# Causal mask of the transposed scores: from a TensorE product to a GpSimd select

## The chip, the cores and the metric

One core of one Trainium2 chip runs the whole program. The time is device microseconds from the start to the end of one execution. The runs shown are three executions of the kernel before, and one more execution was recorded by the hardware profiler.

## What is computed

Three blocks, each added to a residual stream of 512 tokens of width 512: an iterative slot attention over a context of 8192 rows (three iterations, each with a GRU step), a causal self-attention with 16 heads of width 32, and a mixture of six small experts. The change touches the self-attention alone:

```python
q = _rmsnorm(_rope(q), q_norm_w)
k = _rmsnorm(_rope(k), k_norm_w)
attn = jnp.einsum('bqhd,bkhd->bhqk', q, k) * scale
attn = jnp.where(causal[None, None], attn, -jnp.inf)
attn = jax.nn.softmax(attn, axis=-1)
out = jnp.einsum('bhqk,bkhd->bqhd', attn, v).reshape(B, T, C)
return out @ w_out.T
```

## The kernel before

Each engine has its own instruction stream, written out by hand. Streams meet only through counting semaphores: an instruction ends with `then_inc`, and another stream stops at `wait_ge` until the count is there. Within a stream everything runs in the order in which it is written.

Each head is computed twice. The plain scores (queries on partitions, `s_product`) serve only to find the row maxima. The transposed scores (keys on partitions, `st_product`) give the exponentials, and these are directly the operand of the value products. The steps of a head h, with the names in the code:

1. `s_product(h, k)` on TensorE, four row blocks k of 128 queries each, of 128 to 512 keys. The diagonal 128x128 block of each gets a second product of the identity and the mask, `maskb`, which adds -1e30 above the diagonal.
2. `s_maximum(h, k)` on VectorE (L1341), four reductions. The last one waits for `m_kept`, since its bank also holds the turned maxima of the head before.
3. `set_m(h)` on GpSimd (L637, L638, L641), three operations on four columns, which split the maxima in two float16 parts.
4. `turn_m(h)` on TensorE (L1757), four small transposes, and `keep_m(h)` on ScalarE (L906), which copies their result into rows of the query operand.
5. `st_product(h)` on TensorE: four key blocks b against the queries from b x 128 on (512, 384, 128 and 256 columns), in two groups. Here too each block is followed by a mask product over its first 128 columns. The maxima come in through the added rows, so the result is score minus maximum.
6. `exps(h, g)` on ScalarE (L902), two activations of 512 and 768 columns, which write the float32 tile `e32[h % 4]`.
7. `pv(pair, half)` on TensorE, for the heads 2 x pair and 2 x pair + 1 together: value products and row sums in float32, with four 32-column tiles of the array side by side. Half 0 takes the key blocks 0 and 3, half 1 the blocks 1 and 2.

TensorE's stream in iteration h is `st_product(h)`, the four `s_product(h + 2, k)`, `turn_m(h + 1)`, and from h = 2 on `pv(h // 2 - 1, h % 2)`. So in even iterations the first half of a pair is taken, in odd ones the second. After head 15 come both halves of the last pair and then the output products, 12 for each of four groups of heads (`attention_out`).

ScalarE's stream is `exps(h, 0)`, `exps(h, 1)`, `keep_m(h + 1)`. GpSimd's is:

```python
for h in range(H):
    if h + 2 < H:
        set_m(h + 2)
    if h >= 9 and h % 2 == 1:
        far_divide((h - 9) // 2)
    if h == H - 2:
        att_rest(0)
far_divide(FAR_PAIRS - 1)
att_rest(1)
att_rest(2)
```

Division by the row sums: for pairs 0 to 4 ("far" pairs) VectorE copies the pair out of PSUM, the sums go through DRAM and come back inverted and spread, and GpSimd multiplies (`far_divide`, L652). Pairs 5 to 7 are divided by VectorE, with a reciprocal (L1359) and a product (L1366) each. A group g of four heads is then split in a high half (`att_halves`, ScalarE, L912) and a low half (`att_rest`, GpSimd L657 for groups 0 to 2, VectorE L1371 for group 3). The two buffers `att32` are used by turns, so the product of pair 6 (L1366) waits until `att_rest(1)` has read the buffer. TensorE's output products of a group wait for both halves of it.

TensorE's matmuls are all issued in the helper at L1489. Their names in the profile tell them apart: `bm` are the mask products, `cx` and `pt` the query halves of heads 0 to 7 and 8 to 15, and `pn` with 128*32 or `h`, `qu`, `ones` with 128*32 the value products.

Of the kernel before, what the change touches and what calls it, by code (L numbers as in the profile page):

```python
# [23 lines left out]
ALU = mybir.AluOpType  # L24
# [3 lines left out]
P = 128  # L28
D = 512
C = D // P  # L30
K = 512
# [6 lines left out]
H = 16  # L38
# [44 lines left out]
P_AT = (0, 512, 1024, 896)  # L83
S_ROWS = (3, 2, 0, 1)
S_AT = {3: (0, 0), 2: (1, 0), 0: (1, 384), 1: (2, 0)}
FAR_PAIRS = H // 2 - 3
# [4 lines left out]
def slot_kernel(nc, x, ctx, wq, wk, wv, wi_t, wh_u, win_b, small, half, wqkv_t, wout_t, w1_t, w2,  # L91
                proj_t, out):
    stack = ExitStack()
    with stack:
# [3 lines left out]
        def sem(name):  # L98
            return stack.enter_context(nc.semaphore(name))
# [28 lines left out]
        identb, maskb = bm[:, 0:P], bm[:, P:2 * P]  # L128
# [9 lines left out]
        def region(at, n):  # L138
            return pn32[:, at:at + n]


        base = NT * D
# [3 lines left out]
        def take(n):  # L146
# [21 lines left out]
        sum_r = region(ATT_AT + 6 * GU, GU)  # L168
# [8 lines left out]
        ka = region(TAIL_W + 3 * TT * D, 2 * TT * D).bitcast(F16).rearrange("p (h t) -> p h t", t=K)  # L177
# [8 lines left out]
        e32 = (region(TAIL_W + 2 * TT * D, PCOLS), qu_flat.bitcast(F32)[:, 0:PCOLS], h32_flat[:, 0:PCOLS],  # L186
               region(TAIL_W + 5 * TT * D, PCOLS))
# [63 lines left out]
        def tail_src(k, g, j):  # L251
# [13 lines left out]
        st_mm, e_set, pv_mm, att_set, att_high, att_low = (  # L265
            sem(n) for n in ("st_mm", "e_set", "pv_mm", "att_set", "att_high", "att_low"))
# [13 lines left out]
        x32_set, hw_high, hw_low = sem("x32_set"), sem("hw_high"), sem("hw_low")  # L280
        head_sum = sem("head_sum")
        mask_set = sem("mask_set")
        att_rsum = sem("att_rsum")
        pair_kept, sums_inverted, far_set = sem("pair_kept"), sem("sums_inverted"), sem("far_set")
        sums_out = [sem(f"sums_out{n}") for n in range(2)]
        sums_in = [sem(f"sums_in{n}") for n in range(2)]
# [24 lines left out]
        PV_BANK = (ps[3], ps[7])  # L311
# [3 lines left out]
        def pv_rows(pair):  # L315
            at = 64 * (pair % 2)
            return slice(at, at + 64), slice(64 - at, P - at)
# [7 lines left out]
        def qa_rows(h, rows):  # L325
            return qa[h // 8][rows, h % 8]
# [190 lines left out]
        def _(pool):  # L517
# [16 lines left out]
            def iteration(it, first):  # L534
# [27 lines left out]
                if it == 1:  # L562
                    for first_g, last_g, k in PASSES:
                        def add_square(g, j):
# [15 lines left out]
                               pattern=[[-1, P]], channel_multiplier=1).then_inc(mask_set, 1)  # L580
# [50 lines left out]
            def set_m(h):  # L631
                nm = aw[:, 96 + 4 * (h % 2):100 + 4 * (h % 2)]
                scaled = aw[:, 104 + 4 * (h % 2):108 + 4 * (h % 2)]
                pool.wait_ge(s_max, 4 * h + 4)
                if h >= 12:
                    pool.wait_ge(far_set, (h - 10) // 2)
                pool.tensor_scalar(qm[:, h % 4, :, 0], nm, 1 / S_MAX, None, ALU.mult).then_inc(m_high, 1)  # L637
                pool.tensor_scalar(scaled, nm, 1 / S_MAX, None, ALU.mult).then_inc(m_scaled, 1)  # L638
                pool.wait_ge(m_high, h + 1)
                pool.wait_ge(m_scaled, h + 1)  # L640
                pool.tensor_tensor(qm[:, h % 4, :, 1], scaled, qm[:, h % 4, :, 0], ALU.subtract).then_inc(m_set, 1)  # L641

            def far_divide(pair):
                rows, _ = pv_rows(pair)
                pool.wait_ge(inverses_in[pair % 2], 32 * (pair // 2 + 1))
                pool.wait_ge(m_set, min(2 * pair + 12, H))
                if pair >= 1:
                    pool.wait_ge(far_set, pair)
                if pair >= 3:
                    pool.wait_ge(att_high, 1)  # L650
                    pool.wait_ge(att_low, 1)
                pool.tensor_tensor(att32[pair // 2 % 2][rows], pair32[pair][rows], inv_wide[rows], ALU.mult).then_inc(far_set, 1)  # L652

            def att_rest(g):
                pool.wait_ge(att_high, g + 1)
                pool.wait_ge(far_set, (2, FAR_PAIRS, FAR_PAIRS)[g])
                pool.tensor_tensor(att_t[:, g, :, 1], att32[g % 2].rearrange("p (i t) -> p i t", i=TT), att_t[:, g, :, 0],  # L657
                                   ALU.subtract).then_inc(att_low, 1)

            set_m(0)  # L660
            set_m(1)
            for h in range(H):
                if h + 2 < H:
                    set_m(h + 2)
                if h >= 9 and h % 2 == 1:
                    far_divide((h - 9) // 2)
                if h == H - 2:
# [4 lines that stand above are left out]
# [289 lines left out]
        def _(dve):  # L961
# [355 lines left out]
            for n in range(2 * TT):  # L1317
# [4 lines left out]
                o = (n % 2) * 64  # L1322
# [31 lines left out]
            def invert(pair):  # L1354
                rows, from_rows = pv_rows(pair)
                dve.wait_ge(pv_mm, pair + 1)
                if pair - 2 >= FAR_PAIRS:
                    dve.wait_ge(att_set, pair - 1 - FAR_PAIRS)
                dve.reciprocal(sum_r[rows], PV_BANK[pair % 2][from_rows, :]).then_inc(att_rsum, 1)  # L1359

            def divide(pair):
                rows, _ = pv_rows(pair)
                dve.wait_ge(att_rsum, pair + 1 - FAR_PAIRS)
                dve.wait_ge(att_high, pair // 2 - 1)
                dve.wait_ge(att_low, pair // 2 - 1)
                dve.tensor_tensor(att32[pair // 2 % 2][rows], PV_BANK[pair % 2][rows, :], sum_r[rows], ALU.mult)\  # L1366
                    .then_inc(att_set, 1)
# [19 lines left out]
            for pair in range(FAR_PAIRS, H // 2):  # L1387
                invert(pair)
                divide(pair)
# [97 lines left out]
        def _(pe):  # L1487
            def mm(o, w, r, start=True, stop=True, **kw):
                return pe.matmul(o, w, r, start=start, stop=stop, **kw)  # L1489

            def turn(o, i):
                return pe.transpose(o, i, ident)  # L1492
# [10 lines left out]
            for first_k, half_in in ((0, wqk_in), (C // 2, wqk_rest_in)):  # L1503
                pe.wait_ge(half_in, 32)
                for c in range(C):
                    for k in range(first_k, first_k + C // 2):
                        ins = mm(ps[c][:, :], wq_s[:, k, c * P:(c + 1) * P], wk_s[:, k, :], k == 0, k == C - 1)
# [17 lines left out]
            for c in range(C):  # L1525
                pe.wait_ge(wqk_kept, c + 1)
                for i in range(TT):
                    ins = turn(ps[c][:, i * P:(i + 1) * P], x_s[:, i, c * P:(c + 1) * P])
# [231 lines left out]
            def st_product(h):  # L1760
                pe.wait_ge(m_kept, h + 1)
                for g, blocks in enumerate(P_BLOCKS):
                    if h >= 1:
                        pe.wait_ge(e_set, 2 * (h - 1) + g + 1)
                    for b in blocks:
                        o = ps_all[:, P_AT[b]:P_AT[b] + K - b * P]
                        mm(o, ka[:, h, b * P:(b + 1) * P], qa_rows(h, slice(0, P))[:, b * P:K], True, False, skip_group_check=True)
                        ins = mm(o[:, 0:P], maskb, identb, False, True, skip_group_check=True)
                    ins.then_inc(st_mm, 1)

            def pv(pair, half):
                if pair == 0 and half == 0:
                    pe.wait_ge(v_set_act, 2)
                    pe.wait_ge(v_set_dve, 2)
                if half == 0:
                    pe.wait_ge(e_set, 4 * pair + 4)
                    if 2 <= pair < FAR_PAIRS + 2:
                        pe.wait_ge(pair_kept, pair - 1)
                    elif pair >= 2:
                        pe.wait_ge(att_set, pair - 1 - FAR_PAIRS)  # L1780
                for b in ((0, 3), (1, 2))[half]:
                    for part in range(2):
                        for k in range(2):
                            h = 2 * pair + k
                            at = (64 * (pair % 2 ^ part)) + k * HD
                            v = v32[:, b, h * HD:(h + 1) * HD] if part == 0 else ones[:, 0:HD]
                            ins = mm(PV_BANK[pair % 2][at:at + HD, b * P:K], v, e32[h % 4][:, P_AT[b]:P_AT[b] + K - b * P],
                                     b == 0, b == TT - 2, skip_group_check=True, tile_position=(0, at))
                if half == 1:
                    ins.then_inc(pv_mm, 1)  # L1790
# [21 lines left out]
            for h in range(H):  # L1812
                st_product(h)
                if h + 2 < H:
                    for k in range(4):
                        s_product(h + 2, k)
                if h + 1 < H:
                    turn_m(h + 1)
                if h >= 2:
                    pv(h // 2 - 1, h % 2)  # L1820
            pv(H // 2 - 1, 0)
            pv(H // 2 - 1, 1)
            pe.wait_ge(e_set, 2 * H)
            for g in range(HG):
# [52 lines left out]
            for i in range(TT):  # L1877
                ins = pe.transpose(ps[6][0:W3, :].bitcast(F16)[:, i * P:(i + 1) * P], w3[:, i], ident16)
# [68 lines left out]
```

## Time and profile before

| | |
|---|---|
| median of 3 runs | 1503.78 us (1502.76 to 1503.81) |
| the profiled execution | 1500.83 us |
| its span in the trace | 1499.0 us |
| start of the first and last exponentials (L902) | 1360.0 and 1405.9 us of the span |
| mask products, plain and transposed | 128, at 219 ns recorded each |
| busy over the span: TensorE, VectorE, ScalarE, GpSimd | 98%, 58%, 39%, 9% |

A matmul's recorded duration includes its way through the array. Neighbours overlap, so what one costs is read from start to start. An idle time in brackets stands ahead of the instruction, with what ended it.

### The profile page before, as it was taken

Reading aid. Unit: us, or ns where it says so; the run is one execution under the profiler, and the core shown is the slowest. Engines: PE = TensorE matmul, PEld = TensorE weight load, DVE = VectorE, ACT = ScalarE, POOL = GpSimd, SP = SyncE. Lnnn points to the kernel's source line nnn. Section 1 sums busy time; section 2 is a strip of 40 time slices with the busy share of each in tenths; the row PEclk is TensorE's granted clock in tenths of the full one; section 3 lists DMA queues with packets and bytes.
Section 4 is the critical chain, followed back from the end, with each engine's and each line's share of the span. In section 5 each row is a group of like instructions: output and inputs, shape, how many; then the busy total and the mean of one; then the engine's idle time right before and its main releaser. Section 6 shows DMA issues by size and latency. Waiting matters only on the chain.

```text
span 1499.0 us, 23503 instructions
## 1 busy us (share of the span) xinstructions
PE 1475.3 (98%) x7207; PEld 685.1 (46%) x7207; DVE 865.6 (58%) x1824; ACT 578.9 (39%) x1112; POOL 136.7 (9%) x284
## 2 busy tenths in 40 slices
PE   9999999999999999999999999999999999999999
PEld 5434444444444344444444443444444444445563
DVE  2487877777643555555554445666665555476743
ACT  1845454444322444443223223444443222157431
POOL 0111111111000000000000000000000002072400
PEclk9999999999999999999999999999999999999999
DMA  8276666655425233331112232333332122100000
GB/s 324 76 187 186 189 182 176 153 155 152 133 85 120 84 99 98 100 108 58 49 49 77 78 99 72 104 103 100 98 98 78 49 77 77 43 1 6 17 1 28
DMA packets 147395, 148.78 MB, mean 99 GB/s; under 512 B 84426, under 2 KB 84682, under 8 KB 147348
## 3 DMA queue, kind: packets, MB, share of 16 engines
q1 hardware_dynamic: 147076, 147.13, 33.8%
q0 software_dynamic: 272, 1.05, 0.2%
q8 instruction: 26, 0.43, 0.1%
q14 instruction: 21, 0.17, 0.0%
HBM read 106.16 MB, written 25.21 MB: 88 GB/s over the span
## 4 chain that ended last, share of the span: by engine, by line
PE 91%; DVE 5%; ACT 2%; issue 1%; POOL 1%; DMA 0%; DVEq 0%; SPq 0%; POOLq 0%; ACTq 0%
PE banks L1489 90%; PE banks L1723 1%; ACT qu L678 0%; POOL ea L620 0%; PE banks L1492 0%; DVE ea L1121 0%; DVE ea L1210 0%; DMA pn<-in_wk 0%; DVE rb L1093 0%; DVE hs L970 0%; DVE qu L1207 0%; DVE qu L1112 0%; PE banks L1757 0%; DVE pn L970 0%; DVE diag L1091 0%
## 5 line engine op out<-in xcount | busy, mean ns | idle before, releaser
L1489 PE MATMUL banks<-qu,pt 128*128 128x512 f16 x2304 | 529.4, 379 | 5.9 <-DVE qu L1112 3.4
L1489 PE MATMUL banks<-ah,pn 128*128 128x512 f16 x2304 | 528.8, 379 | 2.4 <-DVE ah L1141 2.3
L1489 PEld LDWEIGHTS banks<-qu,pt 128*128 128x128 f16 x2304 | 224.6, 98 | 280.4 <-DVE ea L1121 5.4
L1489 PEld LDWEIGHTS banks<-ah,pn 128*128 (+1 forms) x2304 | 223.2, 98 | 280.2 <-issue 14.9
L758 ACT ACTIVATE ea<-banks,st 128x512 f32<-128x512 f32 x192 | 149.2, 777 | 506.9 <-DVE st L1131 506.9
L1141 DVE SCALAR_TENSOR_TENSOR ah<-ea,st,ah 128x512 f16<-128x512 f32 x192 | 144.3, 752 | 151.7 <-ACT ah L763 151.7
L1129 DVE TENSOR_REDUCE st<-banks 128x1 f32<-128x512 f32 x192 | 132.6, 691 | 109.5 <-PE banks L1489 109.5
L1489 PE MATMUL banks<-pn 128*128 128x512 f16 (+4 forms) x720 | 182.7, 408 | 0.9 <-DMA pn<-in_wk 0.9
L763 ACT ACTIVATE ah<-ea,st 128x512 f16<-128x512 f32 x192 | 138.6, 722 | 81.6 <-DVE st L1139 81.6
L1144 DVE SCALAR_TENSOR_TENSOR acc<-ea,st,acc 128x512 f32<-128x512 f32 x192 | 143.2, 746 | 0.0
L1489 PE MATMUL banks<-hs,wr 128*128 128x512 f16 x576 | 129.2, 379 | 0.2
L1489 PEld LDWEIGHTS banks<-pn 128*128 128x128 f16 (+2 forms) x720 | 80.5, 115 | 82.6 <-issue 31.5
L1489 PE MATMUL banks<-qu,wr 128*128 128x512 f16 x432 | 96.1, 379 | 0.6 <-ACT qu L678 0.6
L1489 PEld LDWEIGHTS banks<-hs,wr 128*128 128x128 f16 x576 | 56.2, 99 | 69.4 <-issue 5.2
L1137 DVE RECIPROCAL st<-st 128x1 f32<-128x1 f32 x192 | 31.0, 161 | 89.4 <-ACT ea L758 86.2
L527 POOL TENSOR_TENSOR st<-st 128x1 f32<-128x1 f32 (+1 forms) x78 | 45.6, 584 | 290.3 <-DVE st L1105 177.2
L1489 PEld LDWEIGHTS banks<-qu,wr 128*128 128x128 f16 x432 | 41.8, 98 | 53.0 <-ACT qu L678 2.0
L1237 DVE TENSOR_SCALAR ea<-banks,st,gb 128x512 f32<-128x512 f32 x12 | 9.7, 809 | 75.9 <-ACT ea L827 75.9
L970 DVE SCALAR_TENSOR_TENSOR pn<-cx,st,pn 128x512 f32 (+1 forms) x64 | 48.1, 752 | 8.8 <-DVE pn L1099 0.8
L544 POOL TENSOR_TENSOR st<-st 128x1 f32<-128x1 f32 x64 | 19.6, 307 | 283.4 <-ACT junk L754 283.4
L1131 DVE TENSOR_SCALAR st<-st 128x1 f32<-128x1 f32 x192 | 41.1, 214 | 6.8
L827 ACT ACTIVATE ea<-banks,gb,st 128x512 f32<-128x512 f32 x12 | 9.3, 778 | 90.2 <-PE banks L1489 90.2
(242 smaller groups left out, 1008.3 us busy)
## 6 DMA issues: line engine op xcount, KB each, us to landing
pt<-pt_scratch SPq DMA_DIRECT2D x128, 256.0 KB, 2.7
wr<-weight_units SPq DMA_DIRECT2D x84, 256.0 KB, 2.6
cx<-in_ctx SPq DMA_DIRECT2D x64, 256.0 KB, 3.0
pt_scratch<-pt SPq DMA_DIRECT2D x64, 256.0 KB, 3.0
weight_units<-wr SPq DMA_DIRECT2D x28, 256.0 KB, 3.0
cx<-in_wqkv_t SPq DMA_DIRECT2D x24, 256.0 KB, 2.7
cx<-in_w_t SPq DMA_DIRECT2D x24, 256.0 KB, 2.7
cx<-in_w SPq DMA_DIRECT2D x24, 256.0 KB, 2.7
```

The source lines that it names most:

```text
L527: pool.tensor_tensor(dst, src, st[:, 0:1].to_broadcast([P, n]), ALU.pow).then_inc(done, 1)
L544: pool.tensor_tensor(st[:, 44 + j:45 + j], st[:, 40 + j:41 + j], st[:, 1:2], ALU.add).then_inc(cx_ms, 1)
L758: act.activation(ea[:, j % 2], SC[j % 2][:, :], ACT.Exp, bias=st[:, 80 + j % 2:81 + j % 2], scale=st[:, 25:26], accum_out=st[:, 84 + j % 2 ...
L763: act.activation(ah[:, j % 2, 0], ea[:, j % 2], ACT.Copy, scale=st[:, 92 + j % 2:93 + j % 2]).then_inc(attn_high, 1)
L970: dve.scalar_tensor_tensor(dst, src, scale, high, ALU.mult, ALU.subtract).then_inc(done, 1)
L1129: dve.reduce_max(st[:, 88 + b:89 + b], SC[b][:, :], AX.X).then_inc(soft_step, 1)
L1131: dve.tensor_scalar(st[:, 80 + b:81 + b], st[:, 88 + b:89 + b], st[:, 28:29], None, ALU.mult)\
L1137: dve.reciprocal(st[:, 90 + b:91 + b], st[:, 84 + b:85 + b]).then_inc(soft_step, 1)
L1141: dve.scalar_tensor_tensor(ah[:, b, 1], ea[:, b], st[:, 92 + b:93 + b], ah[:, b, 0], ALU.mult, ALU.subtract)\
L1144: dve.scalar_tensor_tensor(acc[:, :], ea[:, b], st[:, 92 + b:93 + b], acc[:, :], ALU.mult, ALU.add)\
L1489: return pe.matmul(o, w, r, start=start, stop=stop, **kw)
L1723: ins = pe.transpose(bank[:, (h % 8) * P:(h % 8 + 1) * P], qk3[n % 2][:, h].rearrange("p a d -> p (a d)"), ident16)
```

## The change

The mask product of the transposed scores is left out. The exponentials are then taken of unmasked values, and GpSimd overwrites with zeros what lies above the diagonal in the four 128x128 diagonal blocks of each head's exponentials, with two selects of two blocks each. The value products wait for the selects instead of the exponentials. The plain scores keep their mask product.

```diff
@@ GpSimd
+            def mask_e(h):
+                pool.wait_ge(e_set, 2 * h + 2)
+                if h >= 10:
+                    pool.wait_ge(far_set, (h - 8) // 2)
+                e = e32[h % 4]
+                for d in (e[:, 0:2 * K].rearrange("p (b t) -> p b t", b=2)[:, :, 0:P],
+                          e[:, P_AT[3]:P_AT[2] + P].rearrange("p (b t) -> p b t", b=2)):
+                    pool.affine_select(out=d, in_=d, compare_op=ALU.is_ge, fill=0.0, base=0, pattern=[[0, 2], [1, P]],
+                                       channel_multiplier=-1).then_inc(e_masked, 1)
+
             for h in range(H):
                 if h + 2 < H:
                     set_m(h + 2)
+                mask_e(h)
                 if h >= 9 and h % 2 == 1:
                     far_divide((h - 9) // 2)
...
@@ far_divide
                 pool.wait_ge(m_set, min(2 * pair + 12, H))
+                pool.wait_ge(e_masked, min(4 * pair + 20, 2 * H))
@@ VectorE, invert and divide
-                dve.reciprocal(sum_r[rows], PV_BANK[pair % 2][from_rows, :]).then_inc(att_rsum, 1)
+                step(dve.reciprocal(sum_r[rows], PV_BANK[pair % 2][from_rows, :]))
...
-                dve.wait_ge(att_rsum, pair + 1 - FAR_PAIRS)
@@ TensorE, st_product
-                        mm(o, ka[:, h, b * P:(b + 1) * P], qa_rows(h, slice(0, P))[:, b * P:K], True, False, skip_group_check=True)
-                        ins = mm(o[:, 0:P], maskb, identb, False, True, skip_group_check=True)
+                        ins = mm(o, ka[:, h, b * P:(b + 1) * P], qa_rows(h, slice(0, P))[:, b * P:K], skip_group_check=True)
@@ TensorE, pv
-                    pe.wait_ge(e_set, 4 * pair + 4)
+                    pe.wait_ge(e_masked, 4 * pair + 4)
```

## Rows read from the trace of the kernel before

**Rows 1.** The page's busy times: us (share of the span) xinstructions, TensorE's row.

```profile
PE 1475.3 (98%) x7207; PEld 685.1 (46%) x7207; DVE 865.6 (58%) x1824; ACT 578.9 (39%) x1112; POOL 136.7 (9%) x284
```

**Rows 2.** Busy time of each engine in one stretch of the heads, 6 us.

```profile
core 0: us, PE busy (x) PEld busy (x) DVE busy (x) ACT busy (x) POOL busy (x), PEclk, DMA share, GB/s
1368.00:1374.00 6.00, 6.00 (x74) 3.88 (x71) 4.13 (x9) 4.48 (x6) 1.34 (x6) 1.00 0.01 3
```

**Rows 3.** Timeline, heads 7 to 9: start us, us, engine, line, operation.

```profile
1380.45 0.39 PE L1489 MATMUL banks<-cx,pn 128*128 128x512 f16 x1
...
1380.67 0.22 PE L1489 MATMUL banks<-bm 128*128 128x128 bf16 x1
...
1380.73 0.33 PE L1489 MATMUL banks<-cx,pn 128*128 128x384 f16 x1
...
1380.93 1.66 ACT L902 ACTIVATE pn<-banks,aw 128x512 f32<-128x512 f32 x2 [0.79 <-PE banks L1489]
...
1382.62 0.59 ACT L906 ACTIVATE pt<-banks 32x512 f16<-32x512 f16 x1
...
1383.30 0.42 DVE L1341 TENSOR_REDUCE aw<-banks 128x1 f32<-128x256 f32 x1 [0.24 <-issue]
...
1383.51 0.39 PE L1489 MATMUL banks<-pt,pn 128*128 128x512 f16 x1
...
1383.81 0.23 POOL L637 TENSOR_SCALAR junk<-aw 128x4 f16<-128x4 f32 x1 [2.17 <-DVE aw L1341]
...
1384.12 0.22 POOL L638 TENSOR_SCALAR aw<-aw 128x4 f32<-128x4 f32 x1
...
1384.49 0.21 POOL L641 TENSOR_TENSOR junk<-aw,junk 128x4 f16<-128x4 f32 x1
...
1385.17 0.23 PE L1757 MATMUL banks<-hf,junk 128*32 128x128 f16 x1
...
1385.18 0.62 PE L1489 MATMUL banks<-h,pn 128*32 128x512 f32 x1
...
1386.57 0.39 PE L1489 MATMUL banks<-pt,pn 128*128 128x512 f16 x1
```

**Rows 4.** GpSimd's groups of the whole span by shape: count | busy us, mean ns.

```profile
L657 POOL TENSOR_TENSOR pn<-pn 128x512 f16<-128x512 f32 x3 | 3.4, 1153 | 0.1
...
L539 POOL MEMSET acc<- 128x512 f32 x2 | 1.1, 527 | 0.0
...
L579 POOL TENSOR_SCALAR_AFFINE_SELECT bm<-bm 128x128 bf16<-128x128 bf16 x1 | 0.3, 292 | 0.2 <-POOL bm L577 0.2
...
L577 POOL MEMSET bm<- 128x128 bf16 x1 | 0.2, 197 | 0.0
```

**Rows 5.** Timeline: the starts of heads 1 and 3 on TensorE.

```profile
1362.32 0.39 PE L1489 MATMUL banks<-cx,pn 128*128 128x512 f16 x1 [0.76 <-ACT cx L906]
...
1368.19 0.39 PE L1489 MATMUL banks<-cx,pn 128*128 128x512 f16 x1
```

**Rows 6.** Timeline: head 13's start and the end of the heads.

```profile
1398.83 0.39 PE L1489 MATMUL banks<-pt,pn 128*128 128x512 f16 x1
...
1404.45 1.15 POOL L657 TENSOR_TENSOR pn<-pn 128x512 f16<-128x512 f32 x1
...
1406.90 0.62 PE L1489 MATMUL banks<-h,pn 128*32 128x512 f32 x1
...
1407.58 1.28 POOL L652 TENSOR_TENSOR pn<-qu,hs 64x512 f32<-64x512 f32 x1 [0.54 <-DMA hs<-row_inverses]
...
1408.00 0.49 PE L1489 MATMUL banks<-h,pn 128*32 128x384 f32 x1
...
1409.00 2.27 POOL L657 TENSOR_TENSOR pn<-pn 128x512 f16<-128x512 f32 x2
...
1409.19 10.56 PE L1489 MATMUL banks<-pn 128*128 128x512 f16 x48
...
1410.32 0.68 DVE L1366 TENSOR_TENSOR pn<-banks,pn 64x512 f32<-64x512 f32 x1
...
1416.16 0.69 DVE L1371 TENSOR_TENSOR pn<-pn 128x512 f16<-128x512 f32 x1 [1.04 <-ACT pn L912]
```

More of the change, by code:

```diff
@@ L282, in slot_kernel @@
         mask_set = sem("mask_set")
-        att_rsum = sem("att_rsum")
+        e_masked = sem("e_masked")
         pair_kept, sums_inverted, far_set = sem("pair_kept"), sem("sums_inverted"), sem("far_set")
```

## The prediction

> **What bounds the kernel now.** The page comes first. TensorE has matmuls in flight for 98% of the span [rows 1], but that is an average over the whole program, and the diff touches only the sixteen heads, some 50 us near the end. So the next view is the table of stretches, cut inside the heads: TensorE is busy for the whole 6.00 us at a granted clock of 1.00 (2.4 GHz), VectorE for 4.2, ScalarE for 4.4 and GpSimd for 1.3 [rows 2]. GpSimd looks free. Whether it is free when it is needed only the timeline says, so that is read last, for heads 7 to 9 [rows 3]. I call the start of a head's transposed scores (the 128x512 product) S. S of head 7 is 1380.45, of head 8 1383.51, of head 9 1386.57: a period of 3.06 us.
>
> One period, counted from S of head 7. ScalarE takes the exponentials at +0.48 (both groups, 1.66 us), and then keeps the next head's turned maxima from +2.17 to +2.76. VectorE's last maximum of head 9 waits for those and runs from +2.85 to +3.27. GpSimd's three small operations of head 9's set_m start at +3.36 and end at +4.25 (1384.49 + 0.21) [rows 3]. TensorE could start the next head 0.05 us after +2.76 and does so at +3.06. So TensorE sets the period, and ScalarE's loop of 2.81 us stands close behind it.
>
> The value products of a pair begin in the even iterations. Those of heads 6 and 7 start at 1385.18, S + 4.73 of head 7 [rows 3]. The exponentials of head 7 have been complete since S + 2.14, so that wait is not felt today.
>
> **What the change removes.** Each mask product takes TensorE 0.055 us (1380.67 to the next product's start at 1380.73, rounded) [rows 3]. Its recorded 219 ns overlaps its neighbours. Four go per head, 0.22 us. The twelve periods from S of head 2 to S of head 14 are TensorE's, so they could give 2.64. In the four steps that ScalarE's loop sets (head 0 to 1, 1 to 2, 14 to 15, and 15 to the last value products) only the mask product ahead of the first exponentials counts, 0.055 each. All of it together is 2.86 us, if nothing takes its place.
>
> **What it adds.** Two selects per head on GpSimd, 32 in all, each over 128x256 float32. The trace has one select, 128x128 bf16, 292 ns [rows 4]. From below: a memset goes from 197 ns at 128 columns to 527 at 512, 0.86 ns a column, with 0.09 fixed. Nothing on this engine is quicker, so 128 columns more cost at least 0.11 and the select is at least 0.40. From above: twice the 292 is 0.58, and half of a two-input operation of 512 columns (1153 ns) is 0.58 as well [rows 4]. With a memset's fixed 0.09 the select comes out as 0.09 + 2 x 0.20 = 0.49. I take X = 0.49, between the ends, since it is the only extrapolation made from a select. GpSimd leaves 0.14 us where it waits for its own last result (1407.58 + 1.28 to 1409.00) [rows 6] and 0.08 between two independent operations (1384.04 to 1384.12) [rows 3]. A head's selects therefore take 0.14 + 0.49 + 0.08 + 0.49 = 1.20.
>
> The Trainium skill (GPSIMD Engine Reference, "Performance versus the Vector engine") gives 1.8 cycles an element as the best case of a tight loop on this engine and measures 769 ns for 512 elements. By that rule 256 elements cost 0.38 before dispatch, and the sum below, at 0.09 of dispatch, would be 0.4 us smaller. The case's own row leads to about the same size.
>
> **Where the wait goes.** The selects of head h stand in GpSimd's queue behind set_m of head h + 2. Nothing needs that order, but the queue imposes it. For odd h the value products wanted at S + 4.73 now also get to wait for them. After the change, set_m ends at S + 4.20 (the first mask product is out of its chain), the selects at S + 5.40, and TensorE starts the value products 0.05 later, at S + 5.45. Without the wait it would have wanted them near S + 4.3. A half of the value products with the handover to the next full-array product takes 1.19 (1408.00 to 1409.19) [rows 6], so the next S comes at S + 6.64. Before, two periods were 6.12. Every pair loses 0.52 instead of gaining 0.44. While TensorE waits, ScalarE and VectorE go on, so the even head's selects (ready at about S + 8.2) and its set_m aren't late again: the value products of the odd iterations are the second half of a pair and wait for nothing new.
>
> The sum to S of head 13: head 0 to 1 gives 0.06. Head 1 to 3 took 5.87 before (1362.32 to 1368.19) [rows 5], as ScalarE's loop set its first period, and takes 6.64: +0.77. Five pairs to head 13 lose 0.52 each: +2.60. S of head 13 is 3.31 late.
>
> **The end of the heads**, from S of head 13 (1398.83) [rows 6]. Selects of 13 end at +5.40. The far division of pair 2 takes 0.14 + 1.28: +6.82. Selects of 14: +8.02. The rest of group 0 takes 0.14 + 1.15: +9.31. Selects of 15: +10.51 (their exponentials are there at +8.7). The last pair's value products start at +10.56 and not at +8.07 (1406.90): +2.49. Next late on GpSimd: far divisions 3 and 4 end at +11.93 and +13.35, and the rest of group 1 at +14.63. That matters, because VectorE's division of pair 6 overwrites what this operation reads. Before, it ran at 1410.32, just behind 1410.14, when GpSimd was done. It was on the edge already. Now it starts at +14.68. From there to the last group's low half the trace shows 1410.32 to 1416.85, 6.53 us [rows 6], so the last group of the output products can begin at +21.2. TensorE by itself, at 0.216 an output product (10.56 us for 48, less 0.17 of drain), would be there at 10.56 + 2.29 + 36 x 0.216 = +20.6, before the change at +18.14. I take +21.2: 3.1 later than before. The far division 4, which today waits for a DMA, has its data by then: that transfer depends on far division 2, which moves by only 1.2.
>
> Sum: 3.31 + 3.1 = **6.4 us slower** in the profiled execution, 1500.83 to 1507.2. The median of the runs shown is 1503.78, 2.95 above that execution, and I add the same to it: **1510.2**. Each 0.1 us in X moves this by 1.8 (two selects in six pairs and six in the tail): 0.40 gives +4.8, 0.58 gives +8.0.
>
> The other edits cost nothing. The reciprocal's wait for itself replaces a semaphore that the next instruction waited for at once. The added waits in the far divisions, and the selects' for earlier far divisions, name GpSimd's own earlier work, inside the 0.14. No transfer is added. Behind a late set_m would stand the turned maxima: in the heads with a far division (9 to 13) GpSimd is done with it at S + 6.82, so the next set_m ends near S + 7.7, and TensorE wants it at 6.64 + 1.44 = S + 8.1. That is covered by 0.4 us.
>
> **Rivals.**
> - The select runs at the memset's rate: 0.09 + 256 x 0.86 ns = 0.31. Then the loss is 6.4 - 3.2 = +3.2, 1507.0, about at the edge of what can be told. Against it: the 128-column select took 95 ns more than the 128-column memset. 8 in 100. The Trainium skill (GPSIMD Engine Reference, "Performance pitfalls for Q7 kernels") knows a compare-and-select body unrolled by two at 1.03 cycles an element, which would be this case. Only the one select's 292 ns speaks on it here, and against.
> - The other side: the selects are done in time, and the 2.86 us are gained, 1500.9. GpSimd's idle 2.17 us ahead of set_m [rows 3] speaks for it, if the selects could run there. They stand behind set_m in the queue, and for a gain 18 X must fall by 6.4, to X = 0.13. 5 in 100.
> - GpSimd becomes the bound: a select that costs like a two-input operation of 512 columns and misses more, X = 1.05. GpSimd's pair is then 2 x (0.89 + 0.14 + 2.10 + 0.08) + 1.42 = 7.84 in the far heads, as long as TensorE's 6.64 + 1.12 = 7.76. The time is 6.4 + 18 x 0.56 = +16.5, 1520.3. 10 in 100.
> - The forecast, X from 0.35 to 0.75: 77 in 100.
>
> **The numbers.** The bounds 0.40 and 0.63 (the latter a little beyond the upper row) give 1508.6 and 1512.7. I widen to 1507.3 and 1514.0, which leaves the cheap select, the gain, and the saturated GpSimd outside. Runs of this kernel differ by 0.07%, and I count 0.2%, 3.0 us, as what can be told from no change. The gain of 2.86 sits on that edge and is shared between same and faster. Faster 0.03, same 0.08, slower 0.89.
>
> **What would show it.** No 128x128 bf16 products in the transposed scores (64 mask products left of 128). Selects of 0.4 to 0.6 us, each head's right behind its set_m. TensorE idle for about 0.9 us ahead of the value products in every even iteration, released by GpSimd, and periods that alternate between about 2.8 and 3.8 us. VectorE's division of pair 6 released by GpSimd. Wrong if a select takes under 0.3 or over 0.8 us, or if the first value product doesn't wait for GpSimd.

## The result and the profile after

The changed kernel takes 1505.32 us (median of 20 runs, 1503.96 to 1507.23). The kernel before takes 1502.36 in 20 runs on the same chips (1501.30 to 1503.81). The ratio is 1.0019 with an interval of 1.0013 to 1.0025: **2.9 us slower**, where 6.4 were forecast. The sign was right. The time lies below the forecast range.

Nothing ahead of the heads was changed, yet head 0 started anywhere from 1359.5 to 1362.9 us in the eleven executions profiled here. The traces show what goes with it: six of them have no fall of the granted clock ahead of the heads and reach head 0 at 1359.5 to 1360.3, two have one stretch of 20 us with a mean of 0.91 and reach it at 1361.1, and three have two such stretches and reach it at 1362.2 to 1362.9. So the profiles are compared by one stretch, from the start of head 0's transposed scores to the first addition of the attention to the residual stream (L1394 before, L1405 after). I call it the heads' stretch. Before, it is 1359.52 to 1417.85, 58.33 us; after, 1360.24 to 1421.82, 61.58 us. That is 3.25 more, in line with the runs.

The page of the kernel after, busy times, and the table of stretches for the same 6 us as in [rows 1, 2]:

```profile
PE 1474.1 (98%) x7143; PEld 680.7 (45%) x7143; DVE 865.4 (58%) x1824; ACT 579.1 (39%) x1112; POOL 148.8 (10%) x316
```

```profile
core 0: us, PE busy (x) PEld busy (x) DVE busy (x) ACT busy (x) POOL busy (x), PEclk, DMA share, GB/s
1368.00:1374.00 6.00, 5.89 (x64) 3.32 (x64) 3.81 (x9) 4.18 (x6) 2.59 (x10) 1.00 0.01 3
```

64 matmuls fewer and 32 GpSimd instructions more, as the diff says. The granted clock is still 1.00. TensorE's busy time is no measure of the change: it hardly moved (1475.3 to 1474.1 us). The timeline of the kernel after shows the period, for heads 7 to 9, which answers to [rows 3]:

```profile
1381.60 0.72 PE L1500 MATMUL banks<-cx,pn 128*128 128x512 f16 x4
...
1382.03 1.66 ACT L914 ACTIVATE pn<-banks,aw 128x512 f32<-128x512 f32 x2 [1.06 <-PE banks L1500]
...
1384.39 0.42 DVE L1353 TENSOR_REDUCE aw<-banks 128x1 f32<-128x256 f32 x1 [0.41 <-issue]
1384.44 0.72 PE L1500 MATMUL banks<-pt,pn 128*128 128x512 f16 x4
...
1384.91 0.24 POOL L637 TENSOR_SCALAR junk<-aw 128x4 f16<-128x4 f32 x1 [1.73 <-DVE aw L1353]
1385.22 0.22 POOL L638 TENSOR_SCALAR aw<-aw 128x4 f32<-128x4 f32 x1
...
1385.59 0.21 POOL L641 TENSOR_TENSOR junk<-aw,junk 128x4 f16<-128x4 f32 x1
...
1385.74 0.77 POOL L668 TENSOR_SCALAR_AFFINE_SELECT pn<-pn 128x256 f32<-128x256 f32 x2
...
1385.88 0.40 PE L1768 MATMUL banks<-hf,junk 128*32 128x128 f16 x4
...
1386.56 0.62 PE L1500 MATMUL banks<-h,pn 128*32 128x512 f32 x1 [0.29 <-POOL pn L668]
...
1387.78 0.72 PE L1500 MATMUL banks<-pt,pn 128*128 128x512 f16 x4
```

The four score products follow each other without mask products between them (x4). From S of head 7 (1381.60) the next head starts at +2.84, and set_m of head 9 ends at +4.20, both to the hundredth as forecast. The selects of head 7 end at +4.91, and 0.05 later the value products start, where the profile names the selects as releaser. The head after that starts at +6.18. A pair was 6.12 before. So the wait is there, but it eats only the gain and 0.05 more.

GpSimd's groups by shape in the kernel after, beside [rows 4] (one of the three tiles of the exponentials stands for all):

```profile
L668 POOL TENSOR_SCALAR_AFFINE_SELECT pn<-pn 128x256 f32<-128x256 f32 x16 | 6.2, 410 | 0.0
...
L579 POOL TENSOR_SCALAR_AFFINE_SELECT bm<-bm 128x128 bf16<-128x128 bf16 x1 | 0.3, 293 | 0.2 <-POOL bm L577 0.2
```

The end of the heads, which answers to [rows 6], is where most of the 3.25 us went. Three timelines of the kernel after, of GpSimd, of VectorE, and of TensorE's output products:

```profile
1404.76 0.77 POOL L668 TENSOR_SCALAR_AFFINE_SELECT qu<-qu 128x256 f32<-128x256 f32 x2
1405.76 1.27 POOL L653 TENSOR_TENSOR pn<-hs 64x512 f32<-64x512 f32 x1 [0.23 <-POOL qu L668]
1407.16 0.77 POOL L668 TENSOR_SCALAR_AFFINE_SELECT h<-h 128x256 f32<-128x256 f32 x2
1407.89 1.17 POOL L658 TENSOR_TENSOR pn<-pn 128x512 f16<-128x512 f32 x1
1409.01 0.77 POOL L668 TENSOR_SCALAR_AFFINE_SELECT pn<-pn 128x256 f32<-128x256 f32 x2
1410.00 1.28 POOL L653 TENSOR_TENSOR pn<-h,hs 64x512 f32<-64x512 f32 x1 [0.22 <-issue]
1411.60 1.27 POOL L653 TENSOR_TENSOR pn<-qu,hs 64x512 f32<-64x512 f32 x1 [0.32 <-POOL pn L653]
1413.01 2.27 POOL L658 TENSOR_TENSOR pn<-pn 128x512 f16<-128x512 f32 x2
```

```profile
1409.19 0.69 DVE L1377 TENSOR_TENSOR pn<-banks,pn 64x512 f32<-64x512 f32 x1 [1.82 <-POOL pn L658]
1409.92 3.36 DVE L1371 RECIPROCAL pn<-banks 64x512 f32<-64x512 f32 x1
1414.30 0.68 DVE L1377 TENSOR_TENSOR pn<-banks,pn 64x512 f32<-64x512 f32 x1 [1.02 <-POOL pn L658]
```

```profile
1410.04 0.59 PE L1500 MATMUL banks<-h,pn 128*32 128x512 f32 x1 [1.31 <-DVE pn L1377]
...
1412.33 7.94 PE L1500 MATMUL banks<-pn 128*128 128x512 f16 x36
1420.97 2.75 PE L1500 MATMUL banks<-pn 128*128 128x512 f16 x12 [0.70 <-DVE pn L1382]
```

VectorE's division of pair 6 (1414.30) waits 1.02 us for GpSimd's low half of group 1 (L658). From there the chain is the same as before, and TensorE stands idle for 0.70 us ahead of the last group's output products. The division of pair 5 (1409.19) waits too, 1.82 us for the low half of group 0. The last pair's value products, which overwrite the bank that it reads, start behind it at 1410.04. The selects of head 15 had ended 0.10 us before that division did. In the kernel before these 48 products ran in one row [rows 6].

### The profile page after: what moved, and what is told of

It reads as the page before. It is cut to its first block and busy times, and to the rows that moved or that the text cites. A ratio compares the mean times of both kernels' runs of the same rounds, so it can differ in the third digit from the quotient of the medians.

```text
span 1503.0 us, 23418 instructions
## 1 busy us (share of the span) xinstructions
PE 1474.1 (98%) x7143; PEld 680.7 (45%) x7143; DVE 865.4 (58%) x1824; ACT 579.1 (39%) x1112; POOL 148.8 (10%) x316
```

## The experiments

All are edits of the changed kernel. The runs of one set were timed on one chip with its own runs of the kernel before. The ratios have intervals of about 0.1% to each side. The heads' stretch of the one profiled execution is sharper, since each of its steps can be checked. The granted clock is 1.00 all through it in every trace but one, named below. Where a run has more or fewer selects, the counts in the waits for `e_masked` are adapted; those lines are not all shown.

### No mask in the transposed scores

```diff
-                mask_e(h)
...
-                    pe.wait_ge(e_masked, 4 * pair + 4)
+                    pe.wait_ge(e_set, 4 * pair + 4)
```

> The changed kernel without the selects and without any mask in the transposed scores (left out: the causal zeros of the exponentials). The value products wait for the exponentials again. Theory (the gain of the removed products is real and GpSimd's late selects eat it): the twelve periods that TensorE sets go from 3.06 to 2.84 us, 2.8 to 2.9 us under the kernel before. Rival (the removed products lay under ScalarE's loop, so there was next to nothing to gain): periods stay above 3.0 and the time is within 0.8 us of the kernel before.

Measured: ratio 0.9981 (0.9971 to 0.9990), -2.9 us; heads' stretch 55.74, 2.59 under the kernel before. The period from head 4 to head 13 is 2.84. The gain that the prediction worked out (2.86) is real and can be had. Against this run the selects of the changed kernel cost 5.84 us: 3.09 up to head 13 and 2.75 after it.

### Mask products and selects together

```diff
-                        ins = mm(o, ka[:, h, b * P:(b + 1) * P], qa_rows(h, slice(0, P))[:, b * P:K], skip_group_check=True)
+                        mm(o, ka[:, h, b * P:(b + 1) * P], qa_rows(h, slice(0, P))[:, b * P:K], True, False, skip_group_check=True)
+                        ins = mm(o[:, 0:P], maskb, identb, False, True, skip_group_check=True)
```

> The changed kernel with the mask products put back beside the selects, so the selects' waits alone stand against the kernel before. Theory (a pair's length is set by GpSimd's chain and no longer by TensorE's work): only the mask product ahead of the first exponentials counts, 0.055 us a step, so the time is 0.4 to 0.5 us over the changed kernel, about +3.4 over the kernel before. Rival (product and select costs add up): another 2.9 us over the changed kernel, +5.8 over the kernel before.

Measured: 1.0021 (1.0012 to 1.0030), +3.2 us; heads' stretch 61.92, 0.34 over the changed kernel. A step from an odd head to the next is 3.06 and one from an even head, in which a pair's value products start, 3.16, where the changed kernel has 2.84 and 3.33: the same pair but for 0.05. With the selects in place the removed products are worth 0.34 us in all instead of 2.6. The costs don't add, because GpSimd's chain sets the pair.

### Selects ahead of set_m

```diff
             for h in range(H):
+                mask_e(h)
                 if h + 2 < H:
                     set_m(h + 2)
-                mask_e(h)
```

> One line moved: a head's selects are issued ahead of set_m of head h + 2 and not behind it. Their data are there at S + 2.1, set_m's only at S + 3.3, so both fit. Theory (the order in GpSimd's queue makes the selects late): from head 0 to head 13 the kernel is 2.6 us shorter than before (it was 0.6 longer in the changed kernel); at the end far division 3 now waits behind the selects of head 15, the rest of group 1 and VectorE's division of pair 6 come 1.5 us later after head 15's start; together 1.2 us under the kernel before. Rival (the selects cost what they cost wherever they stand, by their own length or by disturbing other engines): no change against the changed kernel, +2.9.

Measured: 0.9994 (0.9985 to 1.0004), -0.9 us, in the runs no difference; heads' stretch 58.02, 0.31 under the kernel before and 3.56 under the changed one. The same 32 selects on the same engine cost next to nothing up to head 13 once they stand in another place of the queue. Head 0 to 13 took 37.24 and not the 36.7 expected, though, because of one step of 3.28 from head 11 to 12. GpSimd's timeline there, with that of TensorE's transposes behind it:

```profile
1392.68 1.27 POOL L653 TENSOR_TENSOR pn<-hs 64x512 f32<-64x512 f32 x1
1394.08 0.77 POOL L668 TENSOR_SCALAR_AFFINE_SELECT h<-h 128x256 f32<-128x256 f32 x2
1394.93 0.24 POOL L637 TENSOR_SCALAR junk<-aw 128x4 f16<-128x4 f32 x1
```

```profile
1395.89 0.23 PE L1768 MATMUL banks<-hf,junk 128*32 128x128 f16 x1 [0.37 <-POOL junk L641]
```

Behind a far division the selects of an even head, which nobody is waiting for, push back set_m, which TensorE waits for.

### The last pair with mask products

```diff
-                mask_e(h)
+                if h < 14:
+                    mask_e(h)
...
-                    pe.wait_ge(e_masked, 4 * pair + 4)
+                    pe.wait_ge(e_masked, 4 * pair + 4) if 2 * pair + 1 < 14 else pe.wait_ge(e_set, 4 * pair + 4)
```

The transposed scores of heads 14 and 15 have their mask products as before.

> The changed kernel, but heads 14 and 15 keep the mask product and have no selects. Theory (most of what is lost is lost at the end, where GpSimd has the last selects ahead of far divisions 3 and 4 and the rest of group 1): 1.6 us under the changed kernel, +1.3 over the kernel before. Rival (the loss is spread over all pairs): 0.4 us under the changed kernel at most.

Measured: 1.0005 (0.9996 to 1.0014), +0.8 us, in the runs no difference from the kernel before; heads' stretch 59.83, 1.75 under the changed kernel (1.6 expected). Putting four of the 32 selects back into products takes away more than half of the net loss of 3.25.

### Each select cut in two

```diff
-                for d in (e[:, 0:2 * K].rearrange("p (b t) -> p b t", b=2)[:, :, 0:P],
-                          e[:, P_AT[3]:P_AT[2] + P].rearrange("p (b t) -> p b t", b=2)):
+                for b in (0, 1, 3, 2):
+                    d = e[:, P_AT[b]:P_AT[b] + P]
```

> The changed kernel with each select cut in two: four selects of 128x128 float32 per head instead of two of 128x256, over the same elements. If a select's fixed part is what the 292 ns of the one in setup and the 410 ns of those here give (0.17 us fixed, 0.92 ns a column), four take 1.02 to 1.05 us instead of 0.77, and at nine places in a row (six pairs, three heads at the end) the kernel is 2.3 us longer than the changed one, +5.2 over the kernel before. Rival (the number of instructions costs nothing, only elements do): no change against the changed kernel.

Measured: 1.0034 (1.0022 to 1.0047), +5.1 us; heads' stretch 63.97, 2.39 over the changed kernel (2.3 expected). The steps from an even head go from 3.33 to 3.61. GpSimd's timeline and group of this kernel:

```profile
1387.34 1.03 POOL L668 TENSOR_SCALAR_AFFINE_SELECT pn<-pn 128x128 f32<-128x128 f32 x4
```

```profile
L668 POOL TENSOR_SCALAR_AFFINE_SELECT pn<-pn 128x128 f32<-128x128 f32 x32 | 8.3, 295 | 0.0
```

A 128-column select takes 295 ns in float32 and 293 in bf16, so the type made no difference. If the two-block select of 410 ns differs only in its columns, they cost 0.9 ns each and 0.18 us is fixed.

### The same selects, with waits on GpSimd's own results

```diff
             def mask_e(h):
                 pool.wait_ge(e_set, 2 * h + 2)
...
+                pool.wait_ge(m_set, min(h + 3, H))
...
+                    if n == 1:
+                        pool.wait_ge(e_masked, 2 * h + 1)
```

> The changed kernel, but the first select of a head also waits for the end of set_m of head h + 2, and the second for the first. No work is added. Theory (the prediction's 1.20 us for a head's selects was too long mainly because it gave them gaps that only an instruction has that waits for its own engine's result): with the waits the selects end 1.1 us after set_m instead of 0.71, and the kernel is 3.5 us longer than the changed one, +6.4 over the kernel before. Rival (waits on one's own engine are free, only the select's own length was mis-sized): at most 0.5 us longer than the changed kernel.

Measured: 1.0037 (1.0024 to 1.0051), +5.6 us; heads' stretch 64.87, 3.29 over the changed kernel and 6.54 over the kernel before. Some 0.8 us of that belongs to the clock and not to the waits. This is the only trace in which the granted clock falls within the heads: from 1410.30 to 1413.50 us it is 0.50 (1.2 GHz). TensorE's and GpSimd's timelines show what it did:

```profile
1410.31 1.06 PE L1503 MATMUL banks<-pn 128*32 128x512 f32 x1
```

```profile
1414.14 0.88 POOL L671 TENSOR_SCALAR_AFFINE_SELECT pn<-pn 128x256 f32<-128x256 f32 x2 [0.76 <-ACT pn L917]
```

Such a value product is recorded with 0.59 us elsewhere. From the first value products of pair 6 to the next head it took 1.95 us (1.22 in the changed kernel), the exponentials of head 15 came that much later, and its selects waited 0.76 us for them. At the full clock they would have followed the low half of group 0 at once, 0.8 us earlier. So the waits alone cost about 2.5 us over the changed kernel and the run would stand 5.7 over the kernel before, an estimate from these rows. The runs agree (+5.6 against +2.9). That is less than the 3.5 expected and far more than the rival's 0.5. Why the clock fell there, no run shows.

What the waits do is seen where the clock is full:

```profile
1388.52 0.21 POOL L641 TENSOR_TENSOR junk<-aw,junk 128x4 f16<-128x4 f32 x1
1388.87 0.88 POOL L671 TENSOR_SCALAR_AFFINE_SELECT pn<-pn 128x256 f32<-128x256 f32 x2
```

With the waits the first select starts 0.14 after set_m's end (1388.73), without them 0.06 ahead of it (1385.74 against 1385.80). The two take 0.88 instead of 0.77, and so end 1.02 after set_m instead of 0.71. No work was added, and a select still takes 0.41. The steps from an even head go from 3.33 to 3.65. That the 6.54 is near the prediction's 6.4 is chance: head 0 to 13 is 2.51 longer than before (3.31 forecast), and the end of the heads 4.03 (3.1 forecast), with the step from head 14 to 15, in which the clock fell, at 4.48 (in the changed kernel 3.42).

### Selects ahead of set_m in odd heads only

```diff
             for h in range(H):
+                if h % 2 == 1:
+                    mask_e(h)
                 if h + 2 < H:
                     set_m(h + 2)
-                mask_e(h)
+                if h % 2 == 0:
+                    mask_e(h)
```

> Selects ahead of set_m for odd heads only, whose value products are due; even heads as in the changed kernel. It takes away what moving all of them brought in: a head's selects behind a far division and set_m behind both. Theory: head 0 to head 13 takes 36.8 us as without any mask (39.3 before, 37.2 with all selects first), the end of the heads is 1.6 us longer than before as the last heads' selects still stand ahead of far divisions 3 and 4; together 0.8 us under the kernel before. Rival (the 0.45 us step at head 12 of the run with all selects first has another cause): 37.2 stays.

Measured: 0.9992 (0.9983 to 1.0001), -1.2 us, in the runs just short of a difference; heads' stretch 57.64, 0.69 under the kernel before. Head 0 to 13 takes 36.81, as long as without any mask (36.80). The step of 3.28 is gone. The end of the heads is 1.81 longer than before (1.6 expected).

### The same, with mask products in the last pair

```diff
+                if h % 2 == 1 and h < 14:
+                    mask_e(h)
                 if h + 2 < H:
                     set_m(h + 2)
-                mask_e(h)
+                if h % 2 == 0 and h < 14:
+                    mask_e(h)
...
+                        else:
+                            mm(o, ka[:, h, b * P:(b + 1) * P], qa_rows(h, slice(0, P))[:, b * P:K], True, False, skip_group_check=True)
+                            ins = mm(o[:, 0:P], maskb, identb, False, True, skip_group_check=True)
```

> The same, and heads 14 and 15 keep their mask products and have no selects. Theory: the whole gain of the removed products but for the last two heads, 2.5 us under the kernel before (the run without any mask had 2.6 less in the heads). Rival (the end of the heads stays longer whatever is done with the selects): 1 us under at most.

Measured: **0.9980 (0.9971 to 0.9990), -3.0 us**; heads' stretch 55.80, 2.53 under the kernel before. This is the fastest version that leaves nothing out, 0.06 us from the one without any mask. Below is its timeline with the selects of heads 6 and 7 and TensorE:

```profile
1380.72 0.77 POOL L668 TENSOR_SCALAR_AFFINE_SELECT h<-h 128x256 f32<-128x256 f32 x2
...
1381.59 0.77 POOL L668 TENSOR_SCALAR_AFFINE_SELECT pn<-pn 128x256 f32<-128x256 f32 x2
...
1382.74 0.23 POOL L637 TENSOR_SCALAR junk<-aw 128x4 f16<-128x4 f32 x1 [0.38 <-DVE aw L1356]
...
1383.80 0.59 PE L1503 MATMUL banks<-h,pn 128*32 128x512 f32 x1
```

Head 7's selects end 0.38 us before set_m can start and 1.4 before the value products.

### ScalarE's high half one head later

```diff
-                if h == 12:
+                if h == 13:
                     att_halves(0)
```

> The changed kernel, but ScalarE makes the high half of group 0 after head 13 and not after head 12. In the changed kernel it stood there waiting for GpSimd's far division 1, with the exponentials of head 13 behind it. Theory (this wait is the part of the loss at the end of the heads that the selects' own length doesn't explain): the step from head 13 to 14 goes from 3.25 us to about 2.9, and from head 0 to the end of the output products' first group the kernel takes 0.4 to 0.5 us less than the changed one (61.58), about +2.8 over the kernel before. Rival (the wait is covered, since GpSimd is behind anyway): 61.5 stays.

Measured: 1.0020 (1.0011 to 1.0029), +3.0 us, which the runs can't tell from the changed kernel; heads' stretch 61.06, 0.52 under the changed one. The step from head 13 to 14 is 2.84 instead of 3.25. What it removes is seen in ScalarE's timeline of the changed kernel:

```profile
1400.40 0.63 ACT L924 ACTIVATE pn<-pn 128x512 f16<-128x512 f32 x1 [0.91 <-POOL pn L653]
1401.06 1.66 ACT L914 ACTIVATE qu<-banks,aw 128x512 f32<-128x512 f32 x2
```

## Why the prediction was wrong

**The step that failed** is the term "A head's selects therefore take 0.14 + 0.49 + 0.08 + 0.49 = 1.20". They took 0.71, counted from set_m's end. The missing 0.49 has two parts:
- The select is 0.41 and not 0.49, twice, 0.16. The row of 292 ns was split as 0.09 fixed and 0.20 for the columns, with the memset's fixed part. Its own is 0.18 fixed and 0.11 for 128 columns. The lower bound in the prediction, 0.40, was close to the true value.
- The gaps are not there, 0.33. Both were read from rows, but of other instructions. 0.14 is what an instruction pays that waits for its own engine's result (far division 4 ahead of the rest of group 1). The selects wait for ScalarE's, long there, and start 0.06 ahead of their predecessor's end, and 0.05 between themselves likewise. The run with the waits put in shows the first gap at 0.14 and loses about 2.5 us more. The trace of the kernel before had such a pair already: the rest of group 0, which doesn't wait for far division 2, starts 0.03 us ahead of its end (1404.45 in [rows 6], against 1403.21 + 1.27), and the prediction gave it 0.14 there as well.

```profile
1403.21 1.27 POOL L652 TENSOR_TENSOR pn<-hs 64x512 f32<-64x512 f32 x1
```

The 0.08 is between two operations of set_m that don't wait for each other, and it is still there in the kernel after (1384.91 + 0.24 to 1385.22). So a missing wait alone doesn't make the overlap. Why those two leave a gap and the selects none stays open.

The Trainium skill (GPSIMD Engine Reference, "Instruction dispatch") says that one GpSimd instruction's completion holds back what waits for its semaphore, but not the next instruction. The traces agree: 0.06 us of overlap without such a wait, 0.14 of gap with it. The Trainium skill's best case of 1.8 cycles an element for a tight loop (same page, "Performance versus the Vector engine"), weighed in the prediction, would by estimate be 1.5 ns a column at the 1.2 GHz that the page gives. The runs show 0.9, about the 1.03 cycles that the Trainium skill gives (same page, "Performance pitfalls for Q7 kernels") for an unrolled compare and select. So the first rival had the rate right and, at 0.31 us, the fixed part wrong.

**The sum to head 13**: 3.31 forecast, 0.58 measured (39.31 to 39.89). Six pairs at 0.46 account for it: the pair took 6.18 instead of 6.64. The steps of the sum around this term hold: 2.84 for the free period, set_m at +4.20, 0.05 to the value products, 1.19 to 1.22 from there to the next head, the even heads' selects never late.

**The end of the heads**: 3.1 forecast, 2.67 measured (19.02 to 21.69). The forecast chain is there. GpSimd's low half of group 1 releases the division of pair 6, VectorE takes 6.53 us from there to the last low half as before, and TensorE waits for it. But with the shorter selects (three times 0.49) it should have lost only 1.6, so two errors nearly cancelled in the 3.1. On GpSimd two things were left out. ScalarE's high half of group 0 stands in the stream ahead of head 13's exponentials, and it waits for far division 1, which the selects of head 11 had moved. It makes set_m of head 15 and the selects of head 13 behind it 0.5 late, and the last experiment wins that back. The other 0.5 is gaps: the far divisions start 0.22 to 0.32 us after their predecessors instead of 0.14, and the selects of head 14 start 0.13 behind a far division. This part is read from the trace only, and no run takes it apart.

The forecast also had the last pair's value products wait for the selects of head 15 (S of head 13 + 10.56, 2.49 late). They started at +9.91, 1.84 late, and waited for VectorE's division of pair 5, which waited for the low half of group 0. That wait is not in the prediction. The two came within 0.1 us of each other, so it changed little here. TensorE thus reached the output products 1.84 us late, and only what is left of the 2.67 hangs on the division of pair 6.

**The other side** was dismissed on a right ground: the idle time of GpSimd ahead of set_m is large enough for the selects, but they stand behind set_m. The two runs with another order show that this order was the whole cost up to head 13: 39.89 us in the changed kernel, 37.24 with all selects first, 36.81 with those of odd heads first, and 36.80 without any mask. The break-even at X = 0.13 holds for the queue as written and says nothing about the operation, and it carries the error of the gaps. The measured 3.25 at X = 0.41, with the same 18 X, would put it at 0.23 (an estimate). The saturated GpSimd did not come up; it was busy 2.59 of 6.00 us in that stretch, though 7.18 of 8.00 from 1406 to 1414 us.

**What was cheap or neutral** stayed so: the reciprocal's wait (for the last pair 1415.01 + 3.35, and the division at 1418.40), and the clock. Two misread figures don't touch the sum: VectorE and ScalarE are busy 4.13 and 4.48 us in [rows 2], not 4.2 and 4.4. And with the 1.8 cycles an element and 0.09 of dispatch the loss would be 0.3 us smaller, not 0.4.

## What to carry to other kernels

When work moves to an engine with much idle time, find the instruction it will stand behind and the time at which its result is due. In place of the mask products the same 32 selects lost 3.3 us in one order of the queue and gained 0.7 in another, and 28 of them gained 2.5, on an engine busy a tenth of the time. Take a gap between instructions only from a pair with the same kind of wait and, if there is one, of the same length: here the selects paid a gap only where they waited for their own engine. And follow everything late to the end of the stage, along every wait for a buffer: more than half of the net loss went with the selects of two heads of sixteen. When a profiled run comes out at the forecast, look at its granted clock first. One of these came near 6.4 with 0.8 us of a fallen clock in it.

## What the runs showed of the hardware

A GpSimd select costs 0.18 us and 0.9 ns a column, in bf16 and float32 alike, at 128 partitions (293, 295 and 410 ns). Two in a row take 0.77 us, four of half the size 1.03. A wait for the engine's own last result costs 0.2 us between set_m and the first select and 0.11 between the two selects. Two such waits a head made head 0 to 13 longer by 1.93 us (39.89 to 41.82) with no work added. At a granted clock of 0.50 a float32 value product of 512 columns is recorded with 1.06 us instead of 0.59.
